# A four-layer graph network: compare operands and node-stage operands in PSUM, whole turns in edge attention, a later packed turn

**Profile.** One profiled execution on the slowest core, in us unless ns is written; L12 is line 12 of the kernel. 1 busy time (PEld: TensorE's weight loads), 2 busy tenths in 40 slices (PEclk: granted clock), 3 DMA queues, 4 the chain that ended last, 5 costly groups with the idle time before them and its releaser, 6 DMA issues. The chain is left out here.

```text
span 4850.4 us, 89795 instructions
## 1 busy us (share of the span) xinstructions
PE 3665.3 (76%) x20057; PEld 2908.7 (60%) x20144; DVE 3499.0 (72%) x12072; ACT 2372.5 (49%) x6479; POOL 3443.0 (71%) x3543
## 2 busy tenths in 40 slices
PE   5666566657777788879997888868888866555998
PEld 3444466655555555545554666658888865555887
DVE  6666566665444788868886777768888866666888
ACT  1111377764444566645554777734444421111788
POOL 6777677767776777757776777567666637775688
PEclk8666899989999999999998999955555556777999
DMA  5555455547776666645554666534333335555566
GB/s 153 151 150 149 127 155 150 154 127 218 210 210 201 195 208 208 203 113 133 134 133 128 202 200 200 181 82 99 94 92 91 89 96 158 157 157 153 187 225 197
DMA packets 465242, 760.00 MB, mean 157 GB/s; under 512 B 130157, under 2 KB 206840, under 8 KB 465084
## 3 DMA queue, kind: packets, MB, share of 16 engines
q1 hardware_dynamic: 351708, 519.78, 32.8%
q0 software_dynamic: 109760, 235.43, 21.0%
q10 hardware_dynamic: 3616, 3.10, 0.2%
HBM read 468.03 MB, written 289.92 MB: 156 GB/s over the span
## 5 line engine op out<-in xcount | busy, mean ns | idle before, releaser
L135 POOL DMA_INDIRECT n_agg<-tmp_agg,all_last_idx x784 | 787.8, 1005 | 283.4 <-issue 238.3
L135 POOL DMA_INDIRECT e_src<-tmp_x,all_src_idx x784 | 740.8, 945 | 286.6 <-issue 233.5
L135 POOL DMA_INDIRECT e_src<-tmp_table,all_src_idx x392 | 390.6, 997 | 228.9 <-issue 181.8
L135 POOL DMA_INDIRECT n_agg<-tmp_att,all_last_idx x392 | 390.9, 997 | 195.6 <-issue 119.2
L514 ACT ACTIVATE n_out<-n_y,n_shift,n_rs 128x128 f32<-128x128 f32 x1176 | 480.7, 481 | 0.0
L135 POOL DMA_INDIRECT e_src<-in_x,all_src_idx x392 | 381.0, 972 | 130.1 <-issue 118.9
L135 POOL DMA_INDIRECT n_peak<-tmp_peak,all_last_idx x392 | 375.4, 958 | 136.8 <-issue 94.7
L2013 PE MATMUL n_ps_t<-all_ident,n_part 128*128 128x128 f32 x784 | 224.6, 382 | 218.9 <-DVE n_part L1972 218.7
L1281 PE MATMUL e_ps_y<-e_basis,e_xT 128*128 128x512 f32 x784 | 354.7, 595 | 0.0
L2013 PEld LDWEIGHTS n_ps_t<-all_ident,n_part 128*128 128x128 f32 x784 | 175.2, 276 | 242.8 <-DVE n_part L1972 199.9
L893 DVE TENSOR_TENSOR_SCAN e_run<-e_gate,e_run,e_ps_h 128x512 f32<-128x512 bf16 x97 | 124.1, 1279 | 238.6 <-PE e_ps_h L938 238.6
(11 more groups left out here) (340 smaller groups left out, 11704.9 us busy)
## 6 DMA issues: line engine op xcount, KB each, us to landing
tmp_x<-n_out SPq DMA_DIRECT2D x294, 256.0 KB
tmp_agg<-e_out SPq DMA_DIRECT2D x196, 256.0 KB
tmp_peak<-e_out SPq DMA_DIRECT2D x98, 512.0 KB, 3.1
n_x<-tmp_x SPq DMA_DIRECT2D x196, 256.0 KB
tmp_table<-n_tab SPq DMA_DIRECT2D x98, 272.0 KB
tmp_att<-e_out SPq DMA_DIRECT2D x98, 272.0 KB
n_own<-tmp_table SPq DMA_DIRECT2D x98, 272.0 KB
e_keep<-tmp_keep SPq DMA_DIRECT2D x196, 128.0 KB
```

The source lines that it names most:

```text
L135: pool.indirect_dma_start(out[:, k * width:(k + 1) * width], None, table, bass.IndirectOffsetOnAxis(ap=index[:, k:k + 1], axis=0)).then_in ...
```

**Old kernel.**

| | busy us | share of the span | instructions |
|---|---|---|---|
| PE (TensorE matmul) | 3665.3 | 76% | 20057 |
| PEld (weight loads) | 2908.7 | 60% | 20144 |
| DVE (VectorE) | 3499.0 | 72% | 12072 |
| ACT (ScalarE) | 2372.5 | 49% | 6479 |
| POOL (GpSimd) | 3443.0 | 71% | 3543 |

**Task.**

```python
# layer 0: mean of the neighbours
neigh = segment_sum(x[src], dst) / maximum(deg, 1)
out = concat([x, neigh]) @ W.T + b;  out / maximum(norm(out), 1e-12)
# layer 1: maximum over the edges
diffs = x[dst] - x[src]
ef = diffs + relu(concat([diffs, e_feat]) @ W_edge + b_edge)
maxes = where(isneginf(m := segment_max(ef, dst)), 0, m)
x + relu(concat([x, maxes]) @ W_mlp + b_mlp)
# layer 2: relations with 4 bases
relu(segment_sum(sum_b coef[rel, b] * (h @ basis_b)[src], dst) * deg ** -0.5 + h @ loop)
# layer 3: attention with 4 heads of 32 channels
alpha = leaky_relu(a_src[src] + a_dst[dst]);  ex = exp(alpha - segment_max(alpha)[dst])
out = segment_sum(h[src] * ex / segment_sum(ex)[dst], dst) + bias
relu(ln(bn(out)) + bn(x @ res_W + res_b))
# after each layer
x = layernorm(x + layer(x))
```

**Change tried.** In edge sums the row of numbers is copied once into PSUM, as 32-bit floats, and both compares of the tally read it there. In edge attention the denominators and maxima are turned back whole, each into a bank of its own, and ScalarE copies every 32nd column, one copy for each; before, a product with a 128x4 matrix picked the columns. In the node stages operands or results of VectorE move from SBUF to PSUM: the reciprocal degrees, the candidates of the maximum (which is now masked by a stored flag instead of by its size), the sum before the relu, and the attention weights. In the node stage of layer 2 the packed turn (`unpack`) and ScalarE's copy of it come after the chunk's own turn and product.

```diff
@@ edge_sum_rows
+        ps_iota = r.ps("iota")
@@ tallies
-                    dve.tensor_scalar(hot_hi[:, u % 2, k, :], S["iota"][:, 0:HI], S["hi"][:, bass.ds(j, 1)], None, ALU.is_equal)
-                    ins = dve.tensor_scalar(hot_lo[:, u % 2, k, :], S["iota"][:, :], S["lo"][:, bass.ds(j, 1)], None, ALU.is_equal)
+                    dve.tensor_scalar(hot_hi[:, u % 2, k, :], ps_iota[:, 0:HI], S["hi"][:, bass.ds(j, 1)], None, ALU.is_equal)
+                    ins = dve.tensor_scalar(hot_lo[:, u % 2, k, :], ps_iota[:, :], S["lo"][:, bass.ds(j, 1)], None, ALU.is_equal)
...
+            dve.tensor_copy(ps_iota[:, :], S["iota"][:, :]).then_inc(s_iota, 1)
@@ node_mean
+            dve.tensor_copy(ps_rdeg[:, 0:K * NCH], S["rdeg"][:, :]).then_inc(s_rdeg, 1)
...
-                                  columns(S["rdeg"], c).unsqueeze(2).to_broadcast([P, K, F]),
+                                  columns(ps_rdeg, c).unsqueeze(2).to_broadcast([P, K, F]),
@@ edge_max
-        node_has = r.sb("node_has", [P, NCH, K])
+        node_has = S["node_has"]
@@ node_mlp, TensorE
-                    pe.wait_ge(s_up, c - 1)
+                    pe.wait_ge(s_most, c - 1)
@@ node_mlp, VectorE
-                dve.tensor_tensor(four(up[:, u % 2, :]), four(ps_a[u % 2][:, :]), part(u, 1), ALU.subtract).then_inc(s_up, 1)
+                dve.tensor_tensor(four(ps_a[u % 2][:, :]), four(ps_a[u % 2][:, :]), part(u, 1), ALU.subtract).then_inc(s_up, 1)
...
-                dve.tensor_tensor(top[:, u % 2, :], far[:, u % 2, :], up[:, u % 2, :], ALU.max).then_inc(s_top, 1)
+                dve.tensor_tensor(ps_a[u % 2][:, :], far[:, u % 2, :], ps_a[u % 2][:, :], ALU.max).then_inc(s_top, 1)
...
-                dve.scalar_tensor_tensor(most[:, u % 2, :], top[:, u % 2, :], -BIG / 8, top[:, u % 2, :], ALU.is_gt, ALU.mult).then_inc(s_most, 1)
+                has = S["node_has"][:, bass.ds(c, 1), :].rearrange("p c k -> p (c k)").unsqueeze(2).to_broadcast([P, K, F])
+                dve.tensor_tensor(four(most[:, u % 2, :]), four(ps_a[u % 2][:, :]), has, ALU.mult).then_inc(s_most, 1)
@@ node_relations
-                    pe.wait_ge(s_pre, c - 1)
+                    pe.wait_ge(s_y, c - 1)
...
-            run_chunks(pe, (unpack, 11), (turn, 0), (multiply, 1), (turn_out, 7), (table, 8), (project, 9), (pack, 10))
+            run_chunks(pe, (turn, 0), (multiply, 1), (unpack, 11), (turn_out, 7), (table, 8), (project, 9), (pack, 10))
...
-            run_chunks(act, (deviation, 4), (copy_packed, 11), (copy, 0), (copy_out, 7), (normalise, 6), (copy_table, 8),
+            run_chunks(act, (deviation, 4), (copy, 0), (copy_packed, 11), (copy_out, 7), (normalise, 6), (copy_table, 8),
...
-                    ins = dve.scalar_tensor_tensor(pre[:, u % 2, f], agg[:, u, f], S["rroot"][:, bass.ds(c * K + k, 1)], ps_o[u % 2][:, f], ALU.mult, ALU.add)
+                    ins = dve.scalar_tensor_tensor(ps_o[u % 2][:, f], agg[:, u, f], S["rroot"][:, bass.ds(c * K + k, 1)], ps_o[u % 2][:, f], ALU.mult, ALU.add)
...
-                dve.scalar_tensor_tensor(y[:, u, :], pre[:, u % 2, :], 0.0, x[:, u, :], ALU.max, ALU.add).then_inc(s_y, 1)
+                dve.scalar_tensor_tensor(y[:, u, :], ps_o[u % 2][:, :], 0.0, x[:, u, :], ALU.max, ALU.add).then_inc(s_y, 1)
@@ edge_attention
-        ps_d = [r.ps(f"d{i}") for i in range(2)]
+        ps_d = r.ps("d")
+        ps_t = r.ps("t")
@@ back
-                cols = [t.rearrange("f (p k) -> f k p", k=K) for t in (den[:, u, :], top[:, u, 1:CH + 1])]
-                for k in range(K):
-                    for j in range(2):
-                        at = (2 * k + j) * H
-                        ins = pe.matmul(ps_d[u % 2][:, at:at + H], cols[j][:, k, :], S["head_first"][:, :], start=True, stop=True)
+                if reused(c, 1):
+                    pe.wait_ge(s_out, c)
+                for bank, t in ((ps_d, den[:, u, :]), (ps_t, top[:, u, 1:CH + 1])):
+                    cols = t.rearrange("f (p k) -> f k p", k=K)
+                    for k in range(K):
+                        ins = pe.transpose(bank[:, k * F:(k + 1) * F], cols[:, k, :], S["ident"][:, :])
@@ leave
-                act.activation(row[:, :, F:W3], ps_d[u % 2][:, 0:K * 2 * H].rearrange("p (k f) -> p k f", k=K),
-                               ACT.Copy).then_inc(s_out, 1)
+                for j, bank in enumerate((ps_d, ps_t)):
+                    ins = act.activation(row[:, :, F + j * H:F + (j + 1) * H],
+                                         bank[:, :].rearrange("p (k h c) -> p k h c", k=K, h=H)[:, :, :, 0], ACT.Copy)
+                ins.then_inc(s_out, 1)
@@ node_attention
+        ps_w = [r.ps(f"w{i}") for i in range(2)]
...
-                    ins = dve.tensor_tensor(wgt[:, v, j, :], ex[:, v, j, :], flat, ALU.mult)
+                    ins = dve.tensor_tensor(ps_w[v][:, j * K * H:(j + 1) * K * H], ex[:, v, j, :], flat, ALU.mult)
...
-                    w4 = wgt[:, v, j, :].rearrange("p (k h) -> p k h", k=K).unsqueeze(3).to_broadcast([P, K, H, HC])
+                    w4 = ps_w[v][:, j * K * H:(j + 1) * K * H].rearrange("p (k h) -> p k h", k=K).unsqueeze(3).to_broadcast([P, K, H, HC])
```

More of the change, by code:

```diff
@@ L294, in edge_sum_rows @@
         s_hot = r.sem("hot")
+        s_iota = r.sem("iota")
         s_counted = r.sem("counted")
@@ L425, in whole @@
                                   axis=AX.X, op=ALU.add).then_inc(s_coef_out, 1)
+            dve.tensor_copy(ps_iota[:, :], S["iota"][:, :]).then_inc(s_iota, 1)
+            dve.wait_ge(s_iota, 1)
             dve.memset(no_sum[:, :, :], 0.0).then_inc(s_neutral, 1)
@@ L568, in node_mean @@
         ps_o = [r.ps(f"o{i}") for i in range(2)]
+        ps_rdeg = r.ps("rdeg")
         s_w = r.sem("w")
@@ L575, in node_mean @@
         s_mean = r.sem("mean")
+        s_rdeg = r.sem("rdeg")
         s_turned = r.sem("turned")
@@ L692, in _ @@
         def _(dve):
+            dve.tensor_copy(ps_rdeg[:, 0:K * NCH], S["rdeg"][:, :]).then_inc(s_rdeg, 1)
+            dve.wait_ge(s_rdeg, 1)
             dve.wait_ge(s_b, 16)
@@ L990, in node_mlp @@
         xT = r.sb("xT", [P, 4, CH])
-        up = r.sb("up", [P, 2, CH])
         far = r.sb("far", [P, 2, CH])
-        top = r.sb("top", [P, 2, CH])
         most = r.sb("most", [P, 2, CH])
@@ L1378, in node_relations @@
         xT = r.sb("xT", [P, 2, CH])
-        pre = r.sb("pre", [P, 2, CH])
         y = r.sb("y", [P, SLOTS, CH])
@@ L1884, in node_attention @@
         ex = r.sb("ex", [P, 2, 2, K * H])
-        wgt = r.sb("wgt", [P, 2, 2, K * H])
         part = r.sb("part", [P, 2, 2, CH])
@@ L2332, in build @@
              "rdeg": r.sb("rdeg", [P, K * NCH]), "rroot": r.sb("rroot", [P, K * NCH]),
-             "has": r.sb("has", [HI, LO]), "base": r.sb("base", [1, NCH], i32), "rank4": r.sb("rank4", [P, NCH], i32),
+             "has": r.sb("has", [HI, LO]), "node_has": r.sb("node_has", [P, NCH, K]),
+             "base": r.sb("base", [1, NCH], i32), "rank4": r.sb("rank4", [P, NCH], i32),
              "row1": r.sb("row1", [P, NCH]), "slot": r.sb("slot", [P, NCH, 2 * K, K], bf16),
```

**Estimate beforehand.** Limits differ by stage: PE, then VectorE, in edge attention, and GpSimd's gathers elsewhere. From 4869 us it took off 73 for edge attention and 30 for freed gathers, giving about 4766 us, range 4700 to 4835.

**After the run.** Run time went down by 3.3%.

The kernel after takes 4698.9 us (median of 4 runs, 4695.42 to 4712.96) against 4867.56 us (4847.64 to 4876.13): a ratio over the runs of 0.9665, with a 95% interval of 0.9629 to 0.9700, or 163 us less of the 4867.56 us (the two medians lie 169 us apart).

The account below looks back on a forecast made before the run.

Parts of the forecast that it names:

- the chain that the prediction named: Edge attention: ACT's copy-out waits for the last small product, then widens the next logits, then PE turns; round about 7.5 us.
- forecast 2.1: Edge attention: the eight whole turns replacing sixteen product records of 3.8 us a chunk should take about 2.1 us.
- VectorE then sets the pace: Edge attention: with PE's part 1.6 us shorter, VectorE becomes the limit; at most 87 us to win, 73 us counted.
- the later packed turn acts in a stage that gathers pace: nothing: Later packed turn: GpSimd's gathers set its stage's pace, so moving it gains nothing.
- Held gathers: Outside edge attention's turns: PSUM operands free gathers slowed from 945 to 1005 ns; 47 us ceiling in two node stages, 30 counted overall.
- it just fits: Edge sums: compares from PSUM take 0.6 us each, 1.0 us more a chunk, within VectorE's about 1.6 us idle.

**Why the prediction was right in direction and short in size.**

**The main cause: edge attention's round through PE and ScalarE, 87 of about 163 us.** ScalarE's copy-out waited for PE's last small product, the widening of the next logits stood behind that copy, and PE's next turn behind the widening. The trace before shows the last two steps right after a copy-out, which had waited 4.21 us for PE:

```profile
3402.66 0.63 ACT L1850 ACTIVATE e_wide<-e_logit 128x512 f32<-128x512 f32 x1
...
3403.35 1.12 PE L1821 MATMUL e_ps_h<-all_ident,e_src 128*128 128x128 f32 x4 [1.29 <-ACT e_wide L1850]
```

This is the chain that the prediction named. With the whole turns alone the stage fell from 775.9 to 689.2 us and the kernel to 0.9817 of its time. With all small products kept and only the widening put ahead of the copy it fell to 695.7 us, with PE as busy as before (618 us) and the granted clock at 0.52. So the round was the limit, not the amount of PE work by itself and not the clock; the whole turns win by making PE's part short enough (1.4 us, forecast 2.1, where the products took 3.8).

**VectorE then sets the pace: right.** The prediction said that the most to be won is VectorE's wait for those turns, 87 us, and counted 98 times one round's 0.75 us, 73 us. All of it was won. The term was mis-sized because one round was taken for all, when the row with the sum (87.1 us over 93 waits) stood beside it. After the change VectorE is busy for 638.72 of 687.30 us there, and its only listed wait is 0.6 us.

**The step that failed: "the later packed turn acts in a stage that gathers pace: nothing".** Moved alone, it took the node stage of layer 2 from 569.3 to 537.2 us. With the node stages' operands alone moved to PSUM, its gathers fell from 1028 to 946 ns and the stage stayed at 568.9 us: the gathers were done 30 us sooner and the rest ended as late as ever. PE's chain set the pace there: `unpack` came right behind the `pack` of the same chunk and waited for ScalarE's copy between the two, as this row of the waits over the whole trace before shows.

```profile
PE n_ps_c L1546 <- ACT n_packT L1605: 69.0, 98, 0.8
```

In the middle of that stage (2650 to 3070 us) PE was busy for 359.0 of 420 us and waited 55.1 us for this copy, which leaves 6 us. With the chunk's own turn and product in between, that wait is filled: from one chunk's packed turn to the next it took 5.38 us before and with the operands alone moved, and 5.01 us with the packed turn alone moved. I had read gathers with the same 0.30 us between all of them as gathers at their own pace. But a gather that is held counts as busy for all that time, so GpSimd can look full while it runs in step with another engine. In the trace before, 88 gathers of that stage, about one a chunk, were held (took over 0.965 us) by VectorE's `n_y`:

```profile
2899.99 0.68 DVE L1639 SCALAR_TENSOR_TENSOR n_y<-n_pre,n_x 128x512 f32<-128x512 f32 x1
2900.08 1.41 POOL L135 DMA_INDIRECT n_agg<-tmp_agg,all_last_idx  x1 [0.30 <-issue]
```

The operation ends at 2900.67, the gather 0.82 us later, 1.41 us in all where a free one takes 0.94.

**Held gathers, counted at 30 us over all stages: the mechanism right, about 37 us in two stages.** The term said that gathers take longer beside operations of VectorE with two SBUF inputs, and that operands in PSUM free them. With the node operands alone in PSUM, layer 0's node stage fell by 15 us and node attention by 22 us, their gathers from 982 and 997 to 944 ns; the whole kernel came to 0.9908. Products added to the kernel after, with both inputs in SBUF, raised a stage's gathers from 944 to 984 ns and the stage by 17 us; with one input in PSUM, the gathers stayed at 944 ns. That 30 came near 37 is partly luck: the sum counted on four stages, and layer 2's node stage and edge sums gave nothing by it. The Trainium skill, "SBUF — State Buffer", section "Who interferes with whom", says that a VectorE instruction with two SBUF inputs contends with a GpSimd instruction that reads SBUF. The trace agrees for these gathers, which end 0.82 us after the operation that they met. The same section tells of a `tensor_tensor` that did not hold up a DMA and infers that descriptors need only the write side; the measured `tensor_tensor` did hold these gathers, and the measurement decides.

**Edge sums: "it just fits" was right, and nothing was won.** The compare took 0.73 us where I took 0.6. VectorE's busy time in the stage rose from 338 of 500 us to 492 of 498. The stage took 525.1 and 524.9 us in two traces with the compares in PSUM, and 520.9 to 524.3 us in five without. Its gathers hardly moved, 972 to 966 ns, since another operation holds them now, the compare of the relation types, still with 16-bit numbers in SBUF: 87 of the 89 gathers over 0.965 us in the trace after, where the wide compare held about 70 of 97 before. In the row below it ends at 302.91 and the gather 0.83 us later (timeline of the kernel after):

```profile
302.59 0.32 DVE L419 TENSOR_SCALAR e_hot<-e_rel,all_iota_p 100x512 bf16<-100x512 bf16 x1
302.69 1.05 POOL L135 DMA_INDIRECT e_src<-in_x,all_src_idx  x1 [0.30 <-issue]
```

**The node stage of layer 1, 17.5 us longer in the trace after, is not laid to the change.** It keeps an operation with two SBUF inputs (`far`). In the trace before, all 90 held gathers of this stage were held by `most`, which the change gives an input in PSUM; in the trace after, all 74 were held by `far`. So freeing one operation let the gathers run into the next one that still holds them, and where they meet it differs from run to run. With the code of before the stage took 520.1, 520.1, 524.3 and 539.6 us in four traces, with the code of after 537.6, 520.0 and 529.7 us. That the trace after has it at 537.6 is the greater part of why the traces differ by less than the median times.

**The sum.** By the runs with one part alone: whole turns 87, layer 0 15, node attention 22, packed turn 32, compares about -2: 154 us, inside the interval of the ratio (146 to 181 us of 4867.56). The forecast of 102 us missed the packed turn's 32, 14 us in edge attention and 7 us of the gathers, against 2 us lost with the compares; about 9 of the 163 us are placed by no run. That the time still came out at the low end of the range is luck as far as layer 2 goes, since the sum had no term for it.

Left open: why moving the packed turn alone also freed most of layer 2's gathers (1028 to 956 ns) with `n_y` unchanged. That the operation then falls at another time against the gathers fits, as 27 instead of 88 of them were held by it, but it was not tried by itself. Nor was PE's half of that move tried without ScalarE's.

**What to carry to other kernels.**

An engine without gaps is not yet the one that sets the pace: look whether the stage's drain behind its last item grows when it is made faster, and whether single items run longer than their usual time, for a held item counts as busy. Where one engine waits for another's result once a chunk, put the work that doesn't need it in between, or reorder the lists, before making either engine's work smaller: one line of code, ScalarE's list in edge attention, gave 80 of the 87 us that new products, banks and copies gave. Move one input of VectorE's two-input operations to PSUM where gathers of GpSimd set the pace, and check that no other operation of the stage is left for the gathers to run into, and that no compare of 16-bit numbers pays for it (366 ns became 730 here).

**What the runs showed of the hardware beyond expectation.**

A gather that is held ends 0.82 us after the VectorE operation that it met, whether that was a product of two SBUF inputs (layer 0 with added products, 0.83 us), a `scalar_tensor_tensor` (layer 2 before, 0.82 us) or a compare of 16-bit numbers in SBUF with one input (edge sums after, 0.83 us). Two such operations end to end mostly did not hold a gather through both: with two products added to each chunk, 24 gathers that began in the first ended 0.81 to 0.83 us after it, while the second still ran, and five that began late in the first were held to the end of the second.

In edge attention VectorE's scan of the denominators, with its inputs in SBUF, holds gathers too: 66 in the trace after, where an addition of two SBUF inputs (`e_moved`, 80 gathers) held most before. After the change the gathers average 1067 ns (997 before) though the stage is shorter:

```profile
3406.38 1.28 DVE L1813 TENSOR_TENSOR_SCAN e_den<-e_decay,e_den,e_grow 128x512 f32<-128x512 f32 x1
...
3406.92 1.50 POOL L135 DMA_INDIRECT e_src<-tmp_table,all_src_idx  x1 [0.30 <-issue]
...
3407.58 1.26 DVE L1815 TENSOR_TENSOR_SCAN e_num<-e_decay,e_num,e_wrow 128x512 f32<-128x512 f32 x1
```

The gather starts inside the denominators' scan, which ends at 3407.66, and ends at 3408.42, 0.76 us later, while the next scan still runs.

The granted clock of TensorE in edge attention was 0.55 over the stage with the small products and 0.67 with the whole turns, on less busy time (395 against 620 us). It decided little, as the stage came down to 695.7 us at 0.52.
